# A four-layer graph network: attention sums three batches apart, all plain rows in one stage, and gathers written out with and without a bound

### What does this kernel compute?

```python
x = _layernorm(x + _L0_gnn_ref(...))   # attention: softmax over a node's edges, sum of a * x[src]
x = _layernorm(x + _L1_gnn_ref(...))   # x @ W_self + mean(x[src]) @ W_neigh + b
x = _layernorm(x + _L2_gnn_ref(...))   # sum of (x @ W)[src] * (edge_attr @ edge_w) + b
x = _layernorm(x + _L3_gnn_ref(...))   # twice: up to 4 messages of a node sorted, weighted, batch norm
```

### Which lines change?

1. Attention: VectorE makes the one-hot matrices a batch ahead; ScalarE normalises batch n - 2 and TensorE projects batch n - 3 (both one batch later than before), with two PSUM banks in place of one; SyncE stores `own` four batches back, not two.
2. All 98 plain groups are computed after the attention batches, and none in the neighbour-mean stage. The bias is added into a tile of its own, so VectorE no longer waits for the store of the group two before.
3. Neighbour mean: carry and projection run one batch behind the sums.
4. The indirect DMAs of five stages are written out one by one, and read their row numbers from a table in place. In the second and third layer and both sorts the bound on the row number is gone; the first stage keeps it.

```diff
@@ rows_phase
-                def body(i, first, last):
...
-                        pool.wait_ge(idx_ready, n + 1)
...
-                rounds(pool, IT, body)
+                for n in range(NB):
+                    b = n % 2
+                    if n > 1:
+                        pool.wait_ge(multiplied, n - 1)
+                        pool.wait_ge(stored[b], 32 * (n // 2))
+                    for j in range(n * K, n * K + K):
+                        for e, ends in enumerate((t["gidx"], t["didx"])):
+                            pool.indirect_dma_start(
+                                out=g[b][:, e, j - n * K, :], out_offset=None, in_=x[:, :],
+                                in_offset=bass.IndirectOffsetOnAxis(ap=ends[:, j:j + 1], axis=0),
+                                bounds_check=bound, oob_is_err=False).then_inc(gathered[b], 16)
@@ PlainLayer
-        wait_past(dve, self.stored[b], 16 * i)
-        wait_past(dve, self.multiplied, m - 1)
-        nc.vector.tensor_tensor(self.x3[b][:, :, 0:D], self.xb[b][:], ...
+        wait_past(dve, self.normed, m - 1)
+        nc.vector.tensor_tensor(self.xm[b][:], self.xb[b][:], ...
...
+        wait_past(act, self.stored[b], 16 * i)
+        wait_past(act, self.multiplied, m - 1)
         for k in range(W):
-            ins = self.ln.scaled(self.x3[b][:, k, 0:D], self.x3[b][:, k, 0:D], k)
+            ins = self.ln.scaled(self.x3[b][:, k, 0:D], self.xm[b][:, k, :], k)
@@ attention_phase, SyncE
-                        if not first:
-                            store_own(s - 2, b)
+                        if not (isinstance(i, int) and i < 2):
+                            store_own(s - 4, b)
@@ attention_phase, VectorE
-                        bt.onehots(dve, s, b)
                         if behind:
-                            bt.carry(dve, s - 1, 1 - b)
-                            finish(s - 1, i - 1 + b, 1 - b)
-                        if not first:
-                            own(s - 2, i - 1, b)
+                            bt.carry(dve, n - 1, 1 - b)
+                        if not (last and b == 1):
+                            bt.onehots(dve, n + 1, 1 - b)
                         if behind:
-                            ln.factors(dve, s - 1)
+                            finish(n - 1, i - 1 + b, 1 - b)
+                        if third(i, b):
+                            own(n - 3, i - 2 + b, 1 - b)
+                        if behind:
+                            ln.factors(dve, n - 1)
@@ neighbour_mean_phase, GpSimd (gated sums and both sorts alike)
-                def body(i, first, last):
...
-                        pool.wait_ge(idx_ready, n + 1)
-                        wait_past(pool, bt.summed, 2 * (n - 1))
...
-                                bounds_check=bound, oob_is_err=False).then_inc(arrived[b], 16)
-                rounds(pool, IT, body, peeled=2)
+                for n in range(NB):
+                    b = n % 2
+                    wait_past(pool, bt.summed, 2 * (n - 1))
+                    for k in range(K):
+                        j = n * K + k
+                        pool.indirect_dma_start(
+                            out=g[b][:, k, :], out_offset=None, in_=T1[:, :],
+                            in_offset=bass.IndirectOffsetOnAxis(ap=t["gmap"][:, j:j + 1], axis=0)).then_inc(arrived[b], 16)
@@ neighbour_mean_phase, TensorE
+                        if not (first and b == 0):
+                            project(n - 1, 1 - b)
                         pe.wait_ge(arrived[b], 16 * K * (i + 1))
                         bt.sums(pe, n, b, g[b])
-                        if not (first and b == 0) and not (last and b == 1):
-                            pl.multiply(pe, n - 1, 1 - b, first and b == 1, last)
-                        pe.wait_ge(bt.carried, n + 1)
...
```

More of the change, by code:

```diff
@@ L791, in attention_phase @@
     NR = a["rel_w"].shape[0]
-    ET = early // 2
+    ET = NA // HG // 2
+    assert NA % (2 * HG) == 0
     with env.phase() as ctx:
@@ L945, in _ @@
                 finish(NB - 1, IT - 1, 1)
+                own(NB - 3, IT - 2, 1)
+                ln.factors(dve, NB - 1)
                 own(NB - 2, IT - 1, 0)
-                ln.factors(dve, NB - 1)
                 own(NB - 1, IT - 1, 1)
@@ L955, in _ @@
                 rounds(dve, ET, plain, peeled=2)
-                pl.total(dve, early)
+                pl.total(dve, 2 * ET)
                 dve.wait_ge(looked_up, 16 * (NT + C4))
@@ L967, in _, with put, turn @@
                 nc.scalar.activation(ex[:], lg[:], ACT.Exp).then_inc(expd, 1)
[L969 to L973, removed]
-                        ins = ln.scaled(o[b][:, k, :], y[b][:, k, :], k)
[L975 to L980, removed]
+                def put(n, i, b, h):
+                    if h == 0:
+                        act.wait_ge(ln.ready, n + 1)
+                        wait_past(act, x1_stored[b], 16 * i)
+                        wait_past(act, turned, 2 * (n - 1))
+                    for k in range(h * HALF, (h + 1) * HALF):
+                        ins = ln.scaled(o[b][:, k, :], y[b][:, k, :], k)
+                    if h == 1:
+                        ins.then_inc(normed, 1)
+                def turn(n, h):
+                    act.wait_ge(turned, 2 * n + h + 1)
+                    wait_past(act, product, 2 * (n - 1) + h + 1)
+                    nc.scalar.copy(xt[h][:], pst[:]).then_inc(copied, 1)
                 def store(n, b):
@@ L987, in body @@
                     for b in range(2):
-                        s = 2 * i + b
-                        behind = not (first and b == 0)
-                        bt.take(act, s, b)
-                        if not first:
[L992 to L996, removed]
-                rounds(act, IT, body, peeled=2)
[L998 to L1002, removed]
+                        n = 2 * i + b
+                        for h in range(2):
+                            if third(i, b):
+                                turn(n - 3, h)
+                            if not first:
+                                put(n - 2, i - 1, b, h)
+                        if not (first and b == 0):
+                            ln.root(act, n - 1, t["eps"])
+                        bt.take(act, n, b)
+                        if not first:
+                            store(n - 2, b)
+                rounds(act, IT, body, peeled=2)
+                for n in (NB, NB + 1):
+                    for h in range(2):
+                        turn(n - 3, h)
+                        put(n - 2, IT - 1, n % 2, h)
+                    if n == NB:
+                        ln.root(act, NB - 1, t["eps"])
+                    store(n - 2, n % 2)
+                for h in range(2):
+                    turn(NB - 1, h)
                 def plain(i, first, last):
@@ L1007, in plain @@
                         pl.ln.root(act, m, t["eps"])
-                        pl.put(act, m, b)
+                        pl.put(act, m, i, b)
                         pl.store(act, m, b)
@@ L1033, in give_back, with turn @@
                         ins.then_inc(returned, 1)
-                def own(n, b):
+                def turn(n, b, h):
                     pe.wait_ge(normed, n + 1)
[L1037 to L1046, removed]
+                    wait_past(pe, copied, 2 * n + h)
+                    for k in range(HALF):
+                        ins = nc.tensor.transpose(pst[:, k, :], o[b][:, h * HALF + k, :], t["ident"][:])
+                    ins.then_inc(turned, 1)
@@ L1048, in body, with project @@
+                def project(n, h):
+                    pe.wait_ge(copied, 2 * n + h + 1)
+                    wait_past(pe, own_ready, 2 * (n - 1) + h + 1)
+                    for k in range(HALF):
+                        ins = nc.tensor.matmul(psy[h][:, k, :], xt[h][:, k, :], wp[:], start=(k == 0), stop=(k == HALF - 1))
+                    ins.then_inc(product, 1)
                 def body(i, first, last):
                     for b in range(2):
-                        s = 2 * i + b
-                        pe.wait_ge(arrived[b], 16 * (i + 1))
@@ L1052, in body @@
[L1052 to L1056, removed]
+                        n = 2 * i + b
+                        if third(i, b):
+                            turn(n - 3, 1 - b, 0)
+                        if not (first and b == 0):
+                            give_back(n - 1, 1 - b)
+                        if third(i, b):
+                            turn(n - 3, 1 - b, 1)
@@ L1057, in _ @@
+                        pe.wait_ge(arrived[b], 16 * (i + 1))
+                        bt.sums(pe, n, b, g[b])
+                        if third(i, b):
+                            project(n - 3, 0)
+                            project(n - 3, 1)
                 pe.wait_ge(wp_ready, 1)
                 rounds(pe, IT, body, peeled=2)
+                turn(NB - 3, 1, 0)
                 give_back(NB - 1, 1)
-                own(NB - 2, 0)
-                own(NB - 1, 1)
+                turn(NB - 3, 1, 1)
```

(145 more changed lines are left out.)

171 lines of the change are left out of this document (50 added, 121 removed).

### What did one profiled run look like?

How to read it: one execution, slowest core, us unless ns; L and a number is a source line. 1 busy time by engine, 2 the same in 40 slices (tenths; PEclk the granted TensorE clock), 3 DMA queues, 4 the chain that set the end, 5 groups by cost and what they waited for, 6 DMA issues and landing times. The chain is left out here.

```text
span 6893.3 us, 77793 instructions
## 1 busy us (share of the span) xinstructions
PE 3566.9 (52%) x16603; PEld 2720.8 (39%) x16603; DVE 4669.3 (68%) x13844; ACT 2952.7 (43%) x6882; POOL 3901.2 (57%) x3680
## 2 busy tenths in 40 slices
PE   2444444344444543333336775666666777765553
PEld 1333333243444443333335554434343333335443
DVE  5667766544445655555545665888887999878886
ACT  2666666233333543333335564333331222127776
POOL 4777777677777313333326664555554555535666
PEclk8666666666676666666668997787777888887776
DMA  3666666344333544333338996777775777759997
GB/s 102 231 232 235 242 232 225 84 110 111 121 122 129 156 141 122 121 119 119 119 108 241 271 266 192 233 229 233 232 229 212 248 258 248 248 210 337 343 342 263
DMA packets 921239, 1381.73 MB, mean 200 GB/s; under 512 B 169925, under 2 KB 678936, under 8 KB 889573
## 3 DMA queue, kind: packets, MB, share of 16 engines
q1 hardware_dynamic: 521623, 762.15, 34.9%
q10 hardware_dynamic: 270104, 388.88, 15.5%
q0 software_dynamic: 129440, 229.94, 11.5%
HBM read 762.31 MB, written 624.94 MB: 201 GB/s over the span
## 5 line engine op out<-in xcount | busy, mean ns | idle before, releaser
L472 POOL DMA_INDIRECT rows_src_dst<-in_x,idx x800 | 857.6, 1072 | 298.2 <-issue 253.9
L127 ACT ACTIVATE x<-x,ln_nbias,ln_rstd 128x128 f32<-128x128 f32 x2352 | 936.0, 481 | 102.9 <-DVE ln_nbias L123 102.9
L1107 POOL DMA_INDIRECT rows<-x,gi x400 | 398.4, 996 | 863.6 <-DVE gi L1135 750.9
L760 PE MATMUL products<-x 128*128 128x129 f32 x1568 | 353.8, 415 | 838.9 <-ACT x L127 838.9
L1868 POOL DMA_INDIRECT rows<-x_g,gi x400 | 492.6, 1232 | 485.6 <-DVE gi L1894 350.4
L1655 POOL DMA_INDIRECT rows<-x_g,gi x400 | 493.9, 1235 | 435.7 <-DVE gi L1689 277.9
L760 PEld LDWEIGHTS products<-x 128*128 128x128 f32 x1568 | 327.1, 318 | 861.7 <-ACT x L127 861.7
L112 ACT ACTIVATE ln_std<-ln_var,eps 128x8 f32<-128x8 f32 (+1 forms) x444 | 135.6, 305 | 1153.2 <-DVE ln_var L107 1115.5
L607 PE MATMUL pst<-ident,x 128*128 128x128 f32 x784 | 218.1, 434 | 659.0 <-ACT x L127 659.0
L1273 POOL DMA_INDIRECT rows<-x,gi x400 | 401.4, 1003 | 248.5 <-DVE gi L1320 130.8
L127 ACT ACTIVATE x<-y,ln_nbias,ln_rstd 128x128 f32<-128x128 f32 x1200 | 477.8, 483 | 141.2 <-DVE ln_nbias L123 141.2
(11 more groups left out here) (355 smaller groups left out, 10440.8 us busy)
## 6 DMA issues: line engine op xcount, KB each, us to landing
masks<-sort_masks SPq DMA_DIRECT2D x100, 1024.0 KB
x<-x ACTq DMA_DIRECT2D x98, 1024.0 KB, 4.5
x_g<-x ACTq DMA_DIRECT2D x148, 512.0 KB, 5.6
x<-x ACTq DMA_DIRECT2D x100, 512.0 KB
own<-own SPq DMA_DIRECT2D x100, 512.0 KB, 3.1
held<-held_masks SPq DMA_DIRECT2D x100, 512.0 KB
x<-x SPq DMA_DIRECT2D x98, 512.0 KB, 3.2
x_g<-zeros SPq DMA_DIRECT2D x49, 1024.0 KB
```

Source lines behind the costliest of these rows:

```text
L127: return self.nc.scalar.activation(out, src, ACT.Identity, bias=self.nbias[:, k:k + 1], scale=self.rstd[:, k:k + 1])
L472: pool.indirect_dma_start(out=g[b][:, s, k, :], out_offset=None, in_=x[:, :], in_offset=bass.IndirectOffsetOnAxis(ap=idx[b][:, s, k:k + 1] ...
L760: ins = self.nc.tensor.matmul(self.psg[:], self.x3[b][:, k, 0:D], self.x3[b][:, k, :], start=begins and k == 0, stop=ends and k == W - 1)
L1107: pool.indirect_dma_start(out=g[b][:, k, :], out_offset=None, in_=T1[:, :], in_offset=bass.IndirectOffsetOnAxis(ap=gi[b][:, k:k + 1], axis=0),
```

### How long did it take before?

| stretch, us | stage | length | PE | VectorE | ScalarE | GpSimd | DMA share |
|---|---|---|---|---|---|---|---|
| 190 to 1360 | mostly first rows | 1170 | 480.54 | 793.17 | 722.28 | 882.28 | 0.62 |
| 1320 to 1750 | attention, batches | 430 | 186.05 | 182.54 | 131.43 | 318.46 | 0.46 |
| 2210 to 2500 | attention, plain groups | 290 | 151.49 | 179.88 | 149.29 | 73.82 | 0.55 |
| 2600 to 3500 | neighbour mean | 900 | 317.56 | 456.57 | 327.95 | 328.79 | 0.40 |
| 3700 to 4290 | gated sums | 590 | 393.62 | 376.17 | 331.64 | 361.96 | 0.87 |
| 4400 to 5200 | first sorts | 800 | 527.91 | 685.37 | 248.34 | 420.32 | 0.72 |
| 5400 to 6200 | second sorts | 800 | 580.19 | 701.67 | 160.19 | 388.20 | 0.70 |

### Faster or slower?

Run time went down by 10.7%.

The changed kernel takes 6148.63 us (6144.12 to 6162.06, four runs) against 6883.7 us before: a ratio of 0.8934, 95% interval 0.8917 to 0.8952. The profiled execution's span is 6142.3 us in place of 6893.3.

A forecast was written before the change was run, and what follows sets the result against it. No engine was taken to fill a whole stage, so it went stage by stage: 510 + 120 + 40 + 30 + 50 + 30 = 780 us off 6884 gives 6104, raised to 6115 us for unseen hand-overs, between 5990 and 6290.

The forecast's parts named there:

- largest term: Neighbour mean: GpSimd sets the pace at about 10.6 us a batch, 530 us of gathers in place of 1042, 510 us saved.
- The step that failed: Neighbour mean: GpSimd stood 750.9 us for row numbers that VectorE copied late; the change takes away that copy.
- two errors that cancel: Attention: earlier loads bring batches from 18.3 to about 12 us, 300 us saved; plain groups cost 180 more; net 120 saved.
- a term that did not exist: First stage: up to 44 us of waits for row numbers go, and part of the issue gaps: 40 us saved.
- Gated sums: Gated sums stage: DMA is 0.87 busy, 30 us saved.
- Sorts: First sorts: TensorE waited 181.8 us for rows, but VectorE is 0.86 busy, 50 us saved; second sorts: 30 us saved.
- The bound: Gathers: dropping the bound on the row number itself was counted as nothing.
- way to a slower kernel: GpSimd streams: written-out code stalls, gathers without a bound cost twice 1.0 us, time near 7300 us; chance of slower 0.02.

### Why was the prediction right in its sum, and where it was wrong?

The forecast was 6115 us (5990 to 6290), the time is 6149. The sum held, but its largest term had the wrong reason, and it held in part by luck: the neighbour mean and attention gave 80 us more than forecast, and the first stage, the gated sums and the sorts together 112 us less.

**Main cause.** Of the 751 us between the two traces, 561 come from the neighbour-mean stage, and they come from the plain groups leaving it. Moving those groups alone, with copies, loops and bounds untouched, took the stage from 1088 to 566 us, 523 of the 561. While they were inside, each batch of 21 us had to wait in turn for the group's statistics, its normalisation on ScalarE (3.2 us behind another of 3.2) and its products on TensorE, before TensorE could project the batch's sums. Moved alone behind the attention batches the groups cost 6.6 us each, and 5.15 in the changed kernel. Of the remaining 38 us of that stage, 20 are the dropped bound (measured by putting it back) and 3 the loop and copies, which is within what the stage varies. Some 15 are left for the carry and projection running a batch behind; no run took that step by itself.

**The step that failed.** The prediction said that in the neighbour mean GpSimd stood 750.9 us for row numbers copied late, and that the change saves the time by taking the copy away. Writing out that stage's gathers with row numbers read in place, and nothing else, moved nothing in the kernel before: 6882.17 against 6880.82 us, and GpSimd waited 500.1 us for the row buffer in the copy's place. Its wait was real but a passenger: VectorE copied late because the whole batch was late. The waits of the same stage told it, in the kernel before from 2600 to 3500 us:

```profile
PE products L760 <- ACT x L127: 588.3, 42, 14.4
```

TensorE stood 588.3 us for ScalarE's plain group, and over the whole stage only 16.8 us for gathered rows. The number came out close (the gathers take 506.5 us, and 530 were forecast) because the same sentence also took the plain groups away, and because the floor, 400 gathers one after another, was reckoned nearly right: 10.6 us for the eight of a batch, and 10.1 were measured, without the bound.

**Attention: two errors that cancel.** Batches of 12 us were forecast and 10.1 measured, 410 us saved and not 300. The prediction put most of a batch's excess down to loads asked for late, behind the store of `own`, about 7 us a batch. Storing `own` four batches back alone gave 158 us, 3.2 a batch, and ended that wait. The other 251 are left for the new order of the engines: with the store alone TensorE waited for one-hot matrices, which the change makes a batch ahead, but no run took that step by itself. The plain groups met their forecast, 5.15 us each against 5.2. But the forecast took the engines' work as the end of the stage. The 800 indirect DMAs with which GpSimd writes and reads the node map in this stage were overlooked: they used to end at 2310 us, well before the plain groups' 2525, and now end at 2366 us, 80 after them. So the stage gained 149 us and not 230. Part of that is a new collision. The map's gathers, 1016 ns each before, now take 1147 on average. They used to run mostly beside the attention batches; now they run beside the plain groups, where VectorE adds a bias. In the changed kernel's timeline:

```profile
2005.00 1.00 POOL L830 DMA_INDIRECT gmap<-node_map,gidx  x1 [0.30 <-issue]
...
2006.21 1.22 DVE L720 TENSOR_TENSOR x_biased<-x,bias 128x1024 f32<-128x1024 f32 x1
2006.30 2.00 POOL L830 DMA_INDIRECT gmap<-node_map,gidx  x1 [0.30 <-issue]
...
2008.60 0.99 POOL L830 DMA_INDIRECT gmap<-node_map,gidx  x1 [0.31 <-issue]
```

The gather that starts 0.09 us after the addition lasts 2.00 us, its neighbours 1.00. It is so throughout: the 141 of the 400 gathers that overlap such an addition take 1424 ns on average, the other 259 take 996 and none of them over 1024. Against before that is 400 × 0.131 = 52 us over the stage. The Trainium skill (SBUF — State Buffer, "Who interferes with whom") says that VectorE and GpSimd share a pair of ports under an exclusive lock, and that a VectorE instruction with two inputs in SBUF contends with a GpSimd instruction that reads SBUF. The trace agrees: both inputs of the addition lie in SBUF, and the gather is lengthened by 1.00 us where 1.13 are left of the addition. The same section infers that a `tensor_tensor` does not hold up the descriptor generation of a DMA. Here an indirect DMA beside one takes longer on GpSimd, and the measurement decides.

**First stage: a term that did not exist.** 40 us were to come from waits for row numbers and issue gaps; 4 us came, no more than the stage varies. Of the 44 us, 42.2 were one single wait at the start of the stage, behind the clearing of the buffers, and not a little in each batch: the changed kernel has it too, 41.1 us, once. The issue gaps are 253.2 us written out and 253.9 in the loop. A total of waits without its count misled here.

**Gated sums: wrong sign.** 30 us were to be saved, and 23 were lost. Putting the loop and VectorE's copies of row numbers back into the changed kernel takes 25 off again, so their absence costs them. The likely way is the earlier gathers: without the copies TensorE waits 154 us for ScalarE, not 82, and its granted clock is 0.90 in place of 0.94. Which of the two comes first is not shown.

**Sorts: the first right, the second a third.** 50 us were forecast for the first and 47 came. With the loop and copies back 36 of them were gone again, and TensorE waited 220.7 us for gathered rows, not 31.8: late gathers were the cause there. The second gave 10 us, not 30, and kept them with the copies back.

**The bound.** It was counted as nothing and is worth about 25 us of the kernel's time (6174.0 us with it put back, 6148.63 without), 20 of them in the one stage that GpSimd paces. The prediction's way to a slower kernel, a gather without a bound at twice its price and a written-out stream that stalls, did not come: a gather fell from 997 to 944 ns, and 0.30 us lie between two of them as before.

### What carries over to other kernels?

When an engine's longest wait names a producer, ask what that producer was late for, and follow the chain until it closes on itself; here only what lay on the closed chain was worth removing. Side work put into a stage to fill idle engines can cost more than it takes alone, if an in-order engine must finish it before the step that the main loop waits for: here 48 groups that took 6.6 us each elsewhere held the stage up by 523 us. And when two shares of a stage shrink, look at once at the third stream that ran beside them, as it sets the new end.

### What did the runs show of the hardware that was not expected?

- An indirect gather of 128 rows on GpSimd takes 944 ns (median) without and 997 ns with a bound on the row number, and 0.30 us lie between two of them, whether in a loop or written out.
- A VectorE addition of 128 x 1024 with both inputs in SBUF lengthens an indirect gather of 128 single values that starts just after it from 1.00 to 2.00 us.
- In the gated sums, rows that were gathered earlier went with a lower granted TensorE clock (0.90 in place of 0.94) and a stage longer by 25 us; the two kernels differ there only in how the gathers are issued and get their row numbers.
